# New order tables, one other PSUM bank and a new head for the second attention of a token tower

## What was changed

The code is the same; three tables of the second attention differ. Its `wq` product moves from bank B to bank A. In the steady tables tokens stand behind other blocks, the busy blocks of PE's table are 37 in place of 39, and GpSimd's order is another: the split `wsv/1` now stands ahead of `mh/0/3`, and `uo/0`, `uq/2` ahead of `mh/0/2`. In the head GpSimd makes the splits `wsq`, `wsk` ahead of the factor `uv`, and tokens that no early block needs stand later.

```diff
-         True: dict(x="B", m="B", q0="A", k0="B", ct1="A", o0="A", o1="B", wo="A", q1="A", k1="B", ct0="B", v0="A", v1="B", t0="A", t1="A", wq="B", wk="A", wv="A", pl="A")}
+         True: dict(x="B", m="B", q0="A", k0="B", ct1="A", o0="A", o1="B", wo="A", q1="A", k1="B", ct0="B", v0="A", v1="B", t0="A", t1="A", wq="A", wk="A", wv="A", pl="A")}
-    PE="""1:pv/-1/3.3 3:m/0/1,q0_/1/0 5:q0/1/0 7:x/-1/3 9:pv/0/0.0 11:pv/0/0.1 12:k0_/1/0 14:k0/1/0 15:ct1/-1/0 17:pv/0/0.2
-    18:pv/0/0.3 20:o0_/-1/0,m/0/2 22:o0/-1/0 23:o1_/-1/0 24:pv/0/1.0 26:o1/-1/0,wv_/1/0 28:pv/0/1.1 29:wv/1/0,k1_/1/0
-    31:k1/1/0 32:q1_/1/0,q1/1/0 34:pv/0/1.2 36:x/0/0 37:pv/0/1.3 39:m/0/3 40:pv/0/2.0 42:wq_/2/0,wq/2/0,v0_/1/0 44:x/0/1
-    45:v0/1/0 47:pv/0/2.1,pv/0/2.2 49:pv/0/2.3 51:wo_/0/0 52:wo/0/0,v1_/1/0 53:v1/1/0,t0/2/0 54:pv/0/3.0 56:m/1/0,t1/2/0
-    57:x/0/2 59:pv/0/3.1 61:wk_/2/0,wk/2/0,ct0/0/0 63:pv/0/3.2""",
-    DVE="""3:m/0/1 9:x/-1/3 12:q0/1/0 18:k0/1/0 20:m/0/2 22:o0/-1/0 26:o1/-1/0 29:wv/1/0 32:k1/1/0 36:x/0/0 39:m/0/3 40:q1/1/0
-    42:wq/2/0 45:x/0/1 46:v0/1/0 52:wo/0/0 53:v1/1/0 55:m/1/0 59:x/0/2 61:wk/2/0""",
-    ACT="""2:pv/-1/3.3 9:q0/1/0,pv/0/0.0 10:pv/0/0.1 12:pv/0/0.2 14:k0/1/0 16:ct1/-1/0 20:pv/0/0.3 23:pv/0/1.0 29:pv/0/1.1
-    30:k1/1/0 31:pv/0/1.2 37:pv/0/1.3 38:q1/1/0,pv/0/2.0 41:pv/0/2.1 47:pv/0/2.2 50:pv/0/2.3 52:pv/0/3.0 54:t0/2/0
-    56:pv/0/3.1,t1/2/0 57:pv/0/3.2 63:ct0/0/0""",
-    POOL="""4:cs/-1/3 7:uv/1/0 13:mh/0/2 15:uk/2/0 21:mh/0/3 29:vc/0/3 35:uo/0/0 36:uq/2/0 38:wsv/1/0 39:wsq/2/0,cs/0/0 40:mh/1/0
-    41:vc/1/0 44:vc/1/1,vc/1/2 48:cs/0/1 50:wso/0/0 52:mh/1/1 57:rb/0/0,cs/0/2 59:wsk/2/0""",
-    SP="""2:sr/0/3 4:md/0/1 5:prep/2/0 13:sw/1/0,sr/1/0 19:md/0/2 27:rs/0/0 35:st/-1/0 38:md/0/3,sw/1/1 43:sr/1/1 47:md/1/0
-    48:sr/1/2""",
+    PE="""1:pv/-1/3.3 3:q0_/1/0,m/0/1 5:x/-1/3 7:q0/1/0 9:pv/0/0.0 11:pv/0/0.1 12:k0_/1/0 14:k0/1/0 15:ct1/-1/0 17:pv/0/0.2
+    19:pv/0/0.3 21:o0_/-1/0,m/0/2,o0/-1/0 23:pv/0/1.0 24:o1_/-1/0 26:o1/-1/0,wv_/1/0 28:wv/1/0,k1_/1/0 29:k1/1/0
+    31:pv/0/1.1 33:q1_/1/0 34:pv/0/1.2 36:x/0/0,q1/1/0 38:pv/0/1.3 39:m/0/3 40:pv/0/2.0 42:wq_/2/0,wq/2/0,x/0/1
+    44:v0_/1/0,v0/1/0 45:pv/0/2.1 47:pv/0/2.2 49:pv/0/2.3 51:m/1/0,wo_/0/0,wo/0/0 52:v1_/1/0 54:v1/1/0,t0/2/0
+    56:pv/0/3.0,t1/2/0 58:x/0/2 59:pv/0/3.1 61:wk_/2/0,wk/2/0,ct0/0/0 63:pv/0/3.2""",
+    DVE="""3:m/0/1 9:x/-1/3 12:q0/1/0 19:k0/1/0 21:o0/-1/0 22:m/0/2 26:o1/-1/0 29:wv/1/0 33:k1/1/0 36:x/0/0 38:q1/1/0 40:m/0/3
+    42:wq/2/0 44:x/0/1 45:v0/1/0 50:m/1/0 52:wo/0/0 56:v1/1/0 59:x/0/2 61:wk/2/0""",
+    ACT="""2:pv/-1/3.3 11:q0/1/0,pv/0/0.0 14:k0/1/0 15:pv/0/0.1 16:pv/0/0.2 17:ct1/-1/0 18:pv/0/0.3 19:pv/0/1.0,pv/0/1.1
+    21:pv/0/1.2 31:k1/1/0 36:q1/1/0 37:pv/0/1.3 41:pv/0/2.0 45:pv/0/2.1 47:pv/0/2.2 49:pv/0/2.3 52:pv/0/3.0 54:t0/2/0
+    56:t1/2/0 60:pv/0/3.1 61:pv/0/3.2 63:ct0/0/0""",
+    POOL="""10:uv/1/0 16:cs/-1/3 24:uo/0/0 47:vc/0/3 56:uq/2/0 57:mh/0/2,wsv/1/0,mh/0/3 58:uk/2/0 59:wsq/2/0,mh/1/0
+    60:rb/0/0,cs/0/0,wso/0/0 61:vc/1/0,cs/0/1,vc/1/1,cs/0/2 63:mh/1/1,wsk/2/0,vc/1/2""",
+    SP="""9:sr/0/3 14:prep/2/0 21:md/0/1 27:sw/1/0 30:sr/1/0 32:md/0/2 35:sr/1/1 37:rs/0/0,md/0/3 44:sw/1/1 46:md/1/0 48:st/-1/0
+    61:sr/1/2""",
-    True: """-1:prep/0/0,gm/0/0,g/0/0,t0/0/0,t1/0/0,uq/0/0,uk/0/0,uv/0/0,wq_/0/0,wq/0/0,wk_/0/0,wk/0/0,wsq/0/0
-    -1:wsk/0/0,q0_/0/0,q0/0/0,k0_/0/0,k0/0/0,sw/0/0,q1_/0/0,q1/0/0,k1_/0/0,k1/0/0,sw/0/1,sr/0/0,sr/0/1
-    -1:prep/1/0,wv_/0/0,wv/0/0,wsv/0/0,v0_/0/0,v0/0/0,v1_/0/0,v1/0/0,vc/0/0,vc/0/1,vc/0/2,sr/0/2,uq/1/0
-    -1:uk/1/0,gz/0/0,M/0/0.0,M/0/0.1,M/0/0.2,M/0/0.3,M/0/0.4,M/0/0.5,M/0/0.6,M/0/0.7,M/0/0.8,M/0/0.9
-    -1:M/0/0.10,M/0/0.11,M/0/0.12,M/0/0.13,M/0/0.14,M/0/0.15,mh/0/0,M/0/1.0,M/0/1.1,M/0/1.2,M/0/1.3,t0/1/0
-    -1:M/0/1.4,M/0/1.5,M/0/1.6,M/0/1.7,t1/1/0,m/0/0,md/0/0,M/0/1.8,M/0/1.9,M/0/1.10,M/0/1.11,wq_/1/0,wq/1/0
-    -1:M/0/1.12,M/0/1.13,M/0/1.14,M/0/1.15,mh/0/1,wk_/1/0,wk/1/0,wsq/1/0,wsk/1/0""",
+    True: """-1:gm/0/0,prep/0/0,g/0/0,uq/0/0,prep/1/0,t0/0/0,t1/0/0,wq_/0/0,wq/0/0,wk_/0/0,wk/0/0,q0_/0/0,sw/0/0
+    -1:uk/0/0,wsq/0/0,q0/0/0,wsk/0/0,sw/0/1,sr/0/0,k0_/0/0,k0/0/0,q1_/0/0,q1/0/0,k1_/0/0,sr/0/1,sr/0/2
+    -1:k1/0/0,wv_/0/0,wv/0/0,md/0/0,v0_/0/0,v0/0/0,v1_/0/0,v1/0/0,uv/0/0,uq/1/0,wsv/0/0,uk/1/0,gz/0/0
+    -1:t0/1/0,M/0/0.0,M/0/0.1,M/0/0.2,M/0/0.3,M/0/0.4,t1/1/0,M/0/0.5,M/0/0.6,M/0/0.7,M/0/0.8,M/0/0.9
+    -1:M/0/0.10,M/0/0.11,M/0/0.12,M/0/0.13,M/0/0.14,M/0/0.15,wq_/1/0,M/0/1.0,M/0/1.1,M/0/1.2,M/0/1.3
+    -1:M/0/1.4,M/0/1.5,M/0/1.6,M/0/1.7,M/0/1.8,M/0/1.9,m/0/0,M/0/1.10,M/0/1.11,wq/1/0,M/0/1.12,M/0/1.13
+    -1:M/0/1.14,M/0/1.15,wk_/1/0 1:wk/1/0 20:vc/0/0 21:vc/0/1,vc/0/2 47:mh/0/0 55:wsq/1/0 56:mh/0/1 57:wsk/1/0""",
```

## The computation

```python
h = tok_ref(x, emb)                          # gather + sinusoidal positions, (16, 512, 256)
h = h + attn_ref(layernorm(h), ...)          # first attention, 16 heads of 16
h = h + ffn_ref(layernorm(h), ...)           # second attention:

pooled = hidden.mean(axis=1); logits = relu(pooled @ gw1.T + gb1) @ gw2.T + gb2
top_vals, top_idx = top_k(logits, 2); gates = softmax(top_vals)      # one set per sequence
q, k, v = (svd_moe(hidden, p, top_idx, gates) for p in "qkv")       # x@Wm.T + experts + b
attn = softmax(q @ k.T)                      # 512 x 512 for each of 16 heads
out = svd_moe(attn @ v, "o", top_idx, gates)
```

## Baseline

| | before |
|---|---|
| median of 3 runs | 1649.52 us (1649.42 to 1649.83) |
| the profiled execution's own time | 1652.99 us |
| span of the profiled execution | 1651.2 us |
| mean granted TensorE clock, share of full speed | 0.934 |
| PE busy | 1422.7 us, 86% |
| VectorE (DVE) busy | 1284.8 us, 78% |
| ScalarE (ACT) busy | 1106.1 us, 67% |
| GpSimd (POOL) busy | 855.8 us, 52% |

### Its profile

The page is one execution under the profiler, slowest core; times in us unless marked ns, Lnnn a source line. Parts: engine busy times, 40 slices in busy tenths (PEclk is TensorE's granted clock), DMA queues, the critical chain, the costliest instruction groups (busy, mean ns, idle before and its releaser), DMA issues.

```text
span 1651.2 us, 42681 instructions
## 1 busy us (share of the span) xinstructions
PE 1422.7 (86%) x12695; PEld 658.4 (40%) x12695; DVE 1284.8 (78%) x2494; ACT 1106.1 (67%) x1749; POOL 855.8 (52%) x1726
## 2 busy tenths in 40 slices
PE   3387877877878786379999999999999999999997
PEld 2154555545555454222333333333333333333332
DVE  5577777777777774378898988898899889888982
ACT  2355555555555564118887888788788878887886
POOL 5367666666666663533454545455444545454422
PEclk9689889999999997569999999999999999999999
DMA  6446555554555541122223322222232223222211
GB/s 174 125 140 201 169 172 164 174 167 153 172 163 163 189 149 63 39 90 84 88 63 94 103 65 85 83 86 80 83 96 86 61 93 99 67 87 84 75 50 39
DMA packets 176823, 182.35 MB, mean 110 GB/s; under 512 B 25281, under 2 KB 168553, under 8 KB 176753
## 3 DMA queue, kind: packets, MB, share of 16 engines
q1 hardware_dynamic: 173680, 173.07, 33.8%
q0 software_dynamic: 3072, 8.39, 1.8%
HBM read 96.20 MB, written 83.89 MB: 109 GB/s over the span
## 4 chain that ended last, share of the span: by engine, by line
PE 46%; POOL 4%; issue 3%; DVE 2%; ACT 1%; DMA 1%; SPq 1%; POOLq 0%; DVEq 0%; ACTq 0%
PE ctxp L778 13%; PE sc L713 9%; PE mx L723 5%; PE bankT L713 3%; PE bankA L853 3%; PE bankB L853 3%; PE bankB L836 2%; PE bankA L865 2%; PE bankA L836 2%; PE bankB L796 2%; DVE mf L962 1%; PE bankA L821 1%; POOL wh_v L1133 1%; DMA qstack<-q_stack 1%; POOL uc_q L1091 1%
## 5 line engine op out<-in xcount | busy, mean ns | idle before, releaser
L962 DVE TENSOR_REDUCE mf<-mx 128x1 f32<-128x512 f32 x1024 | 662.0, 683 | 85.2 <-PE mx L723 72.9
L896 ACT ACTIVATE prob<-sc,unfit_f 128x512 f32<-128x512 f32 x688 | 453.6, 695 | 116.0 <-PE sc L713 113.7
L723 PE MATMUL mx<-kstack,qstack 56*128 56x512 f16 x1024 | 356.8, 392 | 9.3 <-DVE mf L962 4.9
L778 PE MATMUL ctxp<-prob,vp 128*32 128x512 f32 x2048 | 269.2, 604 | 0.0
L896 ACT ACTIVATE prob<-bankT,unfit_f 128x512 f32<-128x512 f32 x336 | 231.9, 690 | 27.6 <-PE bankT L713 26.2
L713 PE MATMUL sc<-qstack,kstack 58*128 58x512 f16 x688 | 245.1, 385 | 1.3 <-ACT prob L896 1.2
L896 ACT ACTIVATE prob<-sc,unfit_a 128x512 f32<-128x512 f32 x256 | 166.2, 691 | 84.4 <-PE sc L715 84.0
L964 DVE TENSOR_REDUCE mf<-mx 128x4 f32<-128x512 f32 x256 | 168.6, 680 | 55.9 <-PE mx L725 53.6
L1113 POOL TENSOR_SCALAR msmall<-mf 128x16 f32<-128x16 f32 x128 | 32.6, 255 | 328.0 <-DVE mf L962 305.6
L715 PE MATMUL sc<-qstack,kstack 58*128 58x128 f16 x1024 | 100.4, 231 | 82.4 <-issue 61.8
L1075 POOL COPY vp<-vs 128x64 f32<-128x64 f32 x512 | 94.7, 236 | 95.6 <-DVE vs L997 94.2
(11 more groups left out here) (298 smaller groups left out, 2550.7 us busy)
## 6 DMA issues: line engine op xcount, KB each, us to landing
kstack<-k_stack SPq DMA_DIRECT2D x256, 96.0 KB, 2.3
qstack<-q_stack SPq DMA_DIRECT2D x256, 96.0 KB, 2.3
q_stack<-part_q SPq DMA_DIRECT2D x64, 256.0 KB, 2.2
k_stack<-part_k SPq DMA_DIRECT2D x64, 256.0 KB, 2.4
res<-h_rows SPq DMA_DIRECT2D x32, 512.0 KB, 4.0
pe_t<-in_c_pe SPq DMA_DIRECT2D x16, 512.0 KB, 5.3
h_rows<-emb_t SPq DMA_DIRECT2D x16, 512.0 KB, 4.5
q_stack<-part_q SPq DMA_DIRECT2D x64, 128.0 KB, 2.1
```

The costliest lines, as they stand in the source:

```text
L723: return mm(to[:], qstack[rows, g, jj, t * P:(t + 1) * P], kstack[rows, g, jj, :], start=True, stop=True)
L778: last = mm(ctxp[32 * j:32 * j + 32, :], vp[:, step, h, :], prob[:, at + j, :], start=(step == 0), stop=(step == ph.steps - 1))
L896: nc.scalar.activation(prob[:, at, :], scores[ph.score_bank[g * NB + k]][:], ACT.Exp, scale=unfit[fam][:, 0:1]).then_inc(s["exp_done"], 1)
L962: ins = nc.vector.tensor_reduce(to[:, j, t:t + 1], maxima[ph.max_bank[g * NB + k]][:], AX.X, ALU.max, negate=True)
```

## Forecast, written ahead of the run

It took TensorE's order in the second attention's steady loop as the bound. Gains of 7, 3.5 and about 1.5 us summed to 12 us, 1637.5 us; small new waits made it 1639 us, 8 times in 10 between 1625 and 1652 us.

## Timing with the edit

Run time went down by 1.7%.

| | before | after |
|---|---|---|
| median of 4 runs | 1649.47 us (1648.93 to 1649.83) | 1622.71 us (1620.65 to 1624.53) |
| the profiled execution's own time | 1652.99 us | 1620.65 us |
| its span | 1651.2 us | 1618.8 us |

The medians differ by 26.8 us; their quotient is 0.9838. The ratio estimated from the single runs is 0.9825, with a 95% interval of 0.9813 to 0.9837, which would be 28.9 us. The spans of the two profiled executions differ by more, 32.4 us. Of that, 5.0 us lie ahead of the second attention, where the kernels are the same: GpSimd's first scale factor starts at 688.08 us before and at 683.08 us after. Counted from there, before takes 963.1 us and after 935.7 us, 27.4 us less, which lies between the two.

A forecast was written before the change was run, and what follows sets the result against it.

The forecast's parts named there:

- the sum: Second attention: gains of 7 us, 3.5 us and about 1.5 us, together 12 us, giving 1637.5 us before small new waits.
- the step that failed: Steady loop of the second attention: TensorE's order bounds the kernel, while VectorE has a tenth of the time left.
- The split of wh_v: Steady loop: TensorE's value projection no longer waits for GpSimd's late split, 0.46 us each, about 15 items, 7 us.
- Packing: Steady loop, score and maximum pairs: two fewer interrupted blocks at 0.11 us each over 16 items give 3.5 us.
- The deduction: Small new waits, for wq's read-out from bank A and GpSimd's later context split, move 1637.5 us to 1639 us.
- The head: Start of second attention: GpSimd's splits first win 2.1 us, wq in bank A costs 0.7, about 1.5 us stays.
- The way to the other side: Loop: crowded VectorE reads maxima late, TensorE waits another 0.8 us per item, 1662 us; slower by over 0.2% had 0.16.

## Looking back

### Why the prediction was right on the side and wrong on the size

It said faster, to 1639 us with a range from 1625 to 1652. The kernel took 1622.7 us, 26.8 us faster than before, where the sum had 12. A pair, below, is the score tile and the maximum tile of one block of the second attention; its least cost is the time from its start to the start of the next product when nothing is waited for, 0.32 us for one pair and 0.54 us for two in a row. Times per item are differences of starts in the steady loop.

**What bounds the loop: the step that failed.** The prediction took TensorE's order for the only bound, since it went from product to product almost without a gap and VectorE had a tenth of its time left. But the loop is bound by both in turn. There are only two banks for maxima, so wherever VectorE is behind by two, the next maximum tile on TensorE waits, and the busy time of the matmul beside it covers nearly all of the wait. The time that the pairs took above their least cost was 2.52 us per item in before and 1.69 in the changed kernel, 0.83 us less, the largest part of the 1.59 us by which an item became shorter. This is the main cause of the outcome: over 16 items it makes 13 us, nearly all that the sum lacked. That VectorE is what was waited for shows in the starts: the maximum tiles start about 2.5 us per item behind their scores in before and 1.5 in the changed kernel. When VectorE read only half of each maximum, in both kernels, the pairs stood only 0.62 and 0.53 us above their least cost, the old kernel's item fell from 56.86 to 54.66 us and the new one's from 55.27 to 53.97 us, and their difference from 1.59 to 0.69 us. The sum had no term for it; VectorE appeared only as a danger. The sign stood on the page of before: the weight loads of the maximum tiles had waited 69.4 us for VectorE's reads. The Trainium skill, "Perfetto Trace Analysis", Identifying the Most-Contended Engine, says that the busy share of the matmuls is not a good measure of how close TensorE is to its roofline. The traces agree: PE is busy 713 us of the 720 from 820 to 1540 us in before, and 718 us with half reads, where it went through the same work 4% faster.

**The split of wh_v.** Forecast: 0.46 us per item, 7 us. The size per item held, the total less so, and the reason only in part. The wait was 0.62 us from start to start, and moving this split alone in the old kernel gave 0.49 us per item and 4.8 us in all. But the new GpSimd order isn't what ended it: with the new tables for TensorE, VectorE, ScalarE and SyncE and the old one for GpSimd (and the old head) the kernel took 1629.4 us, 21.5 us less than the old kernel beside it, at 55.41 us per item and without that wait, because the product that needs the split had itself moved two blocks back. GpSimd's own new table is worth 1 to 2 us.

**Packing.** Forecast: two interruptions of the pairs fewer at 0.11 us, 3.5 us. It is there: the least cost of the pairs fell from 17.98 to 17.78 us per item, 3.2 us over 16 items.

**The deduction.** Forecast: 1.5 us for small new waits, of the wq product in its new bank and of the context's split. Everything outside the pairs and the wq product grew by 0.08 us per item, 1.3 us over 16 items. The wq product itself waits for nothing in the loop (0.67 us from start to start), and the rest was not put down to a cause, so that the size came out is in part luck.

**The head.** Forecast: 1.5 us through the earlier split of wh_q. The split did come 1.5 us sooner, with the wq product 0.8 us later where 0.7 had been reckoned, but from the first scale factor to the first maximum tile it took 24.5 us against 24.1: the products behind it ran at a lower granted clock (the first k product took 2.51 us in place of 1.74, with 0.50 of the clock granted against 0.98), and a turn was put before the maxima. The difference of 0.4 us itself is within the noise, since the old head took 23.8 to 26.2 us there in nine traces. The head gained all the same, elsewhere. With only the old head put back, the changed kernel took 1628.4 us, 5.7 us more, or 3.4 us when each is counted against the old kernel timed beside it. In the traces, 2.7 us lie between the first maximum tile and the first score, where VectorE's reads are the chain and the new head puts fewer other tokens between them (half reads cut that stretch from 26.0 to 21.4 us in the old kernel), and 2.4 to 3.3 us in the first item. There the granted clock differs too: over the first 6 us after the first score it was 0.50 before, 0.50 with the old head put back and 0.82 after. How much of the first item this is was not separated.

**The way to the other side** was that tokens crowd VectorE, so that TensorE waits another 0.8 us per item. The opposite came about: the pairs held TensorE up 0.83 us less.

What stays open is which of the moved tokens give the 0.83 us. Of the old kernel's waits for VectorE, those in blocks 9, 39, 52 and 63 of the item (0.29, 0.47, 0.23 and 0.21 us) are gone in the changed kernel, while the one in block 7 grew from 0.15 to 0.32 us and one of 0.16 us came in block 33. Putting two of TensorE's tokens near block 39 where the changed kernel has them did end the wait there, but a score three blocks on then waited 0.43 us for ScalarE, whose table hadn't been moved along, and the item kept its length: 56.87 us, and 56.45 us with the early split of wh_v against 56.37 with that split alone. That ScalarE's order is the reason for this new wait is argued from the tables. No small set of the moved tokens was shown to give the gain.

### What to carry to other kernels

Two engines that hand tiles over through two buffers can bound a loop together, as here, with busy shares of 86% and 78%; measure from start to start, subtract the least cost of each group, and see for whom the rest waits. Making one engine's part artificially short in both versions tells, by the difference of the differences, how much of a gain is that engine's. A wait is worth removing only if its stretch doesn't end in another one: find what closes the stretch before moving things inside it. And a token that several engines share has a place in each one's order: moved in one table alone, it can win a wait for one engine and lose it to another.

### What the runs showed of the hardware

- A score and a maximum tile, of 58 and 56 rows, start together on TensorE: one such pair takes 0.32 us until the next full product starts, two in a row 0.53 to 0.54 us, at the full granted clock.
- The same product met another granted clock when the head had shifted a little. Windows of the head of after and then of before (the first number is the length, the one behind the engines' busy times the granted clock):

```profile
703.00:706.00 3.00, 2.83 (x15) 2.02 (x16) 0.07 (x1) 0.00 (x0) 2.65 (x7) 0.53 0.86 252
```

```profile
709.00:712.00 3.00, 2.42 (x23) 1.93 (x20) 1.23 (x2) 0.00 (x0) 0.00 (x0) 1.00 0.80 226
```

  The value projection ran in both, near the lower level of 1.2 GHz in one and at 2.4 GHz in the other. TensorE had stood idle for 3.50 and 3.29 us before it. The rows don't show what decided between the two.
- The unchanged first attention took between 681.6 and 688.1 us in the profiled executions of this study, and from the first scale factor to the first maximum tile kernels with the old head took 23.8 to 26.2 us. A single execution can't show a change of 2 us there; the period of the loop repeats to 0.02 us in most of them.
